# Expert choice and row scatters of a two-layer decoder in four groups instead of three, and a copy of turned rows moved one slot

## The chip, the cores and the metric

One core of a Trainium2 chip runs the whole program in one launch. The metric is the device time of one execution in microseconds (us), the median of several runs.

## The reference, cut to what matters

Two decoder layers on x of 8 batches x 256 tokens x 256 columns, float32. Each layer is self-attention (or a memory layer), attention over a context, and a feed-forward part with experts:

```python
x = x + L0_attn(layernorm(x))                    # 16 heads, window of 64
x = x + L0_xattn(layernorm(x), ctx, ctx, mask)   # 16 heads
x = x + L0_ffn(layernorm(x))                     # 8 experts, 2 per token, capacity 256
x = x + L1_attn(layernorm(x))                    # a memory MLP per chunk of 64
x = x + L1_xattn(ctx, ctx, layernorm(x))         # 16 heads
x = x + L1_ffn(layernorm(x))                     # shared + 8 experts, 2 per token
```

In L0_ffn a router product gives 8 logits a token; softmax, ranking and a count over all earlier tokens give each of a token's two experts a row number, and tokens beyond an expert's capacity are dropped. So the numbering of a batch needs the counts of all batches before it, and an expert can only start when every row has been put in its place.

## The kernel before, in words

The program is written for five engines by hand: TensorE (PE), VectorE (DVE), ScalarE (ACT), GpSimd (POOL) and SyncE (SP, which issues DMAs). Each engine runs its own list in order, and semaphores make one wait for another.

**Slots.** `attention_*(engine, first)` runs both attentions of layer 0 as one stream of 16 batches (first = 0), and the context attention of layer 1 as a stream of 8 (first = 2). A batch has 16 heads, and a head is a slot: the loop `for s in slots(first)` runs on each engine, and each engine's part of slot s is written out in a fixed order. `due(first, s, offset)` tells which batch has a piece of work `offset` slots after its first slot. In a slot PE makes the scores of the head ten slots ahead (line 1076) and the transposed scores of the present head (1092, 1095); DVE takes the row maxima of the scores ahead (710, or 707 without a mask); ACT takes the exponential (1359); POOL adds its two halves (`add_halves`, 894) for the sums; every fourth slot PE attends four heads (`attend`, 1145, 1150). `normalise_heads` (728, 731, DVE), `project_out` (1166, PE) and `add_residual` (737, DVE) close a batch, 20 to 22 slots after its first. Below, z is the slot counted from the first slot of the second attention (s - 128); its last head is z = 127, and the lists go on to z = 151.

**Routing between the slots.** Once a batch of the second attention is closed, DVE takes the mean and the inverse root of the variance of its tokens by groups of batches (`moments`, `group_root`, line 678, by GROUPS and ROOTS). ACT normalises its rows (`normalise_rows`, 410), PE turns them (`row_transposes`, 422), ACT copies them from PSUM (`keep_rows_transposed`, 429), PE makes the router product (`router_logits`, 437) and DVE copies the logits (443). For batch b this is done in the slots z = 16b + 44, 47, 48, 49 and 50, for b up to 5 (TOKENS); batches 6 and 7 follow after the last slot with scores. In the third attention the same five steps serve the second layer's router, in s = 16b + 44 to 50 for b up to 3. In slot 47 ACT's list is: exponential, q cast (1338); in slot 48: exponential, k cast (1338), copy of shift rows and their DMA (`copy_shifts`, 1350, 1352), and then the copy of line 429.

**Choice and scatter.** CHOICE groups the batches: (0, 4), (4, 6), (6, 8). For a group u, `choose` (DVE, parts 0 to 4, lines 460 to 476, with an exponential on ACT, 482) ranks the experts, `count_choice` (PE, 489, 490) counts them, `copy_counts` (DVE, 496, 497) and `place` (DVE, parts 0 to 2, 508 to 527) number the rows; line 525 writes the row numbers. `scatter` (POOL, 541) is an indirect DMA that sends the 128 rows of a tile, for one of its two choices, to `xe_rows` in memory: 32 of them in all, 4 a batch. POOL issues the first six in the slots z = 122 to 127, one a slot, each behind that slot's `add_halves`; the rest follow the attention in `experts_pool`, each group behind its wait for the row numbers.

**Experts.** `experts_sync` waits for all 32 scatters, loads the rows of the first expert (1573), and PE turns them (1512) and multiplies (1524, 1536).

PSUM banks are lent: bank 0 and 1 hold the scores, 2 and 3 the transposed scores, 4 and 5 the attended heads, 6 and 7 projections, turnings and shift rows. The diff's waits (`pe.wait_ge`) say when such a bank is free again.

## Time and profile before

| | before |
|---|---|
| median of 3 runs | 1806.16 us (1804.14 to 1809.3) |
| profiled execution | 1808.8 us |
| its span | 1807.1 us |
| mean granted clock of TensorE | 0.947 |
| PE busy | 1598.5 us (88%), 10381 instructions |
| DVE busy | 982.1 us (54%) |
| ACT busy | 694.7 us (38%) |
| POOL busy | 552.8 us (31%) |

The busy time of PE is near the span, so the stretches where PE stands still, and those where its granted clock is the lower of two levels, are what is left to read. The profile gives the clock as a share of full speed: 1.00 is 2.4 GHz, 0.50 is 1.2 GHz, and a value between them is a mean over a stretch. The first two attentions fill the span up to about 510 us, the experts follow from 549 to about 760 us, and the third attention lies between about 1410 and 1690 us. A line number in a profile row is that of the kernel; "idle before" in brackets is how long the engine stood still ahead of an instruction, and what ended it.

### The profile page before, as it was taken

To read this page: it belongs to the slowest core of one execution; us is meant where nothing else is said; L and a number is where in the kernel's file an instruction comes from. 1 tells how busy PE (TensorE), PEld (TensorE's weight loads), DVE (VectorE), ACT (ScalarE), POOL (GpSimd) and SP (SyncE) were. 2 spreads that over 40 slices of the span, in tenths; PEclk is the share of its full clock that TensorE was granted. 3 is DMA by queue.
4 is the path that set the end of the run, shared out by engine and by line. 5 is a ranking of instruction groups with operands and counts; after the bars stand their busy time and mean duration, and the time that the engine had idled before them with its cause. 6 is when DMAs were issued, how large, how long until landed. Compare 5 with 4: busy or idle time off the path is not lost.

```text
span 1807.1 us, 31231 instructions
## 1 busy us (share of the span) xinstructions
PE 1598.5 (88%) x10381; PEld 1220.8 (68%) x10413; DVE 982.1 (54%) x3297; ACT 694.7 (38%) x1677; POOL 552.8 (31%) x782
## 2 busy tenths in 40 slices
PE   4898999989738999959999999999997688888999
PEld 3666665555425666648889899899886455555887
DVE  6888788776741000126534444344453478778464
ACT  2555555454311211203334343343342355554422
POOL 3666555444371011121111120120100356553100
PEclk8999999998868999979999999999998799999999
DMA  7433432222122332340000000000000333120000
GB/s 162 125 102 99 120 100 64 63 54 60 48 79 92 119 126 83 125 149 1 1 1 1 2 1 1 2 1 1 1 1 0 84 101 88 47 67 2 12 19 18
DMA packets 140190, 100.26 MB, mean 55 GB/s; under 512 B 21878, under 2 KB 133555, under 8 KB 139776
## 3 DMA queue, kind: packets, MB, share of 16 engines
q1 hardware_dynamic: 131888, 89.54, 17.7%
q0 software_dynamic: 3072, 7.45, 1.1%
q10 hardware_dynamic: 5072, 1.26, 0.5%
q8 instruction: 87, 1.43, 0.3%
q14 instruction: 71, 0.58, 0.1%
HBM read 42.11 MB, written 18.91 MB: 34 GB/s over the span
## 4 chain that ended last, share of the span: by engine, by line
PE 54%; issue 20%; POOL 16%; DVE 5%; ACT 2%; DMA 1%; SPq 0%; POOLq 0%; DVEq 0%; ACTq 0%
POOL psums L894 12%; PE bank L1524 6%; PE bank L1536 6%; PE bank L1867 4%; PE bank L613 3%; PE bank L603 3%; PE bank L1930 3%; PE bank L1962 3%; PE bank L1905 2%; PE bank L1883 2%; PE bank L1960 2%; PE bank L1951 2%; PE bank L1903 2%; POOL q_part L888 2%; PE bank L1972 1%
## 5 line engine op out<-in xcount | busy, mean ns | idle before, releaser
L894 POOL TENSOR_TENSOR psums<-arena 128x256 f32<-128x256 f32 x384 | 283.7, 745 | 304.2 <-ACT arena L1359 301.0
L1359 ACT ACTIVATE arena<-bank 128x512 f32<-128x512 f32 (+1 forms) x384 | 212.6, 561 | 292.4 <-PE bank L1095 268.8
L1819 POOL TENSOR_TENSOR arena<-arena,ones 128x256 f32<-128x256 f32 x64 | 46.4, 725 | 458.1 <-ACT arena L2052 458.0
L1076 PE MATMUL bank<-arena 96*128 96x256 bf16 (+1 forms) x768 | 147.9, 277 | 34.9 <-DMA arena<-k_part 15.5
L1095 PE MATMUL bank<-arena 98*128 98x256 bf16 (+1 forms) x768 | 144.4, 270 | 4.7 <-DMA arena<-shift_rows 1.5
L1076 PEld LDWEIGHTS bank<-arena 96*128 96x128 bf16 x768 | 57.9, 101 | 111.2 <-issue 35.4
L710 DVE CUSTOM_DVE_ANT_0 masked<-bank,kmask 128x256 bf16<-128x256 f32 x256 | 96.8, 419 | 50.7 <-PE bank L1076 49.0
L1867 PE MATMUL bank<-ctxs,arena 128*128 128x256 f32 (+1 forms) x512 | 120.7, 360 | 0.2 <-issue 0.2
L1524 PE MATMUL bank<-oT,arena 128*128 128x512 f32 x256 | 114.0, 605 | 1.0 <-ACT oT L1548 1.0
L1536 PE MATMUL bank<-arena 128*128 128x256 f32 x512 | 112.6, 381 | 0.7 <-ACT arena L1555 0.7
L707 DVE TENSOR_REDUCE row_top<-bank 128x2 f32<-128x512 f32 x128 | 86.1, 684 | 47.6 <-PE bank L1076 46.4
L1677 DVE TENSOR_TENSOR arena<-bank,C 128x192 f32<-128x192 f32 x128 | 45.5, 356 | 116.4 <-PE bank L1893 113.6
L1536 PEld LDWEIGHTS bank<-arena 128*128 128x128 f32 x512 | 96.8, 190 | 14.8 <-ACT arena L1555 1.5
L1555 ACT ACTIVATE arena<-bank 128x512 f32<-128x512 f32 x64 | 38.2, 597 | 173.3 <-PE bank L1524 173.3
L1145 PE MATMUL bank<-arena,va 128*32 128x256 f32 (+1 forms) x1536 | 103.0, 389 | 0.0
L1095 PEld LDWEIGHTS bank<-arena 98*128 98x128 bf16 x768 | 76.3, 100 | 37.1 <-issue 3.8
L1867 PEld LDWEIGHTS bank<-ctxs,arena 128*128 128x128 f32 x512 | 90.8, 194 | 7.6 <-issue 0.6
L1502 POOL DMA_INDIRECT out_rows<-arena,target x32 | 31.1, 972 | 211.9 <-DVE arena L1478 187.2
L710 DVE CUSTOM_DVE_ANT_0 masked<-bank,band 128x192 bf16<-128x192 f32 x256 | 78.9, 350 | 29.9 <-PE bank L1076 29.0
L1524 PEld LDWEIGHTS bank<-oT,arena 128*128 128x128 f32 x256 | 49.7, 195 | 60.8 <-issue 59.0
L728 DVE RECIPROCAL inverse<-bank 128x256 f32<-128x256 f32 x48 | 84.0, 1751 | 4.7 <-PE bank L1150 4.6
L628 DVE SCALAR_TENSOR_TENSOR X<-bank,cf,X 128x256 f32<-128x256 f32 (+1 forms) x128 | 56.0, 479 | 52.5 <-PE bank L613 51.6
(337 smaller groups left out, 3521.7 us busy)
## 6 DMA issues: line engine op xcount, KB each, us to landing
arena<-k_part SPq DMA_DIRECT2D x288, 64.0 KB, 2.4
arena<-q_part SPq DMA_DIRECT2D x282, 64.0 KB, 2.4
arena<-in_L_ffn_w SPq DMA_DIRECT2D x16, 1024.0 KB, 7.7
xe_rows<-arena SPq DMA_DIRECT2D x16, 257.0 KB, 4.1
arena<-xe_rows SPq DMA_DIRECT2D x16, 257.0 KB, 8.7
out_rows<-arena SPq DMA_DIRECT2D x16, 256.0 KB, 4.1
ctxs<-in_ctx SPq DMA_DIRECT2D x16, 256.0 KB, 3.0
arena<-in_L_attn_w_kv SPq DMA_DIRECT2D x2, 1024.0 KB, 4.9
```

Source lines behind the costliest of these rows:

```text
L628: ins = nc.vector.scalar_tensor_tensor(X[:, b * TJ + j, :], bank[3 + e % 3][:, j * D:(j + 1) * D], cf[:, b * TJ + j, e:e + 1], X[:, b * TJ ...
L707: nc.vector.reduce_max(row_top[:, i, :], src[:, 0:TJ * cols].rearrange("p (j k) -> p j k", j=TJ), AX.X).then_inc(s_mx, 1)
L710: last = nc.vector.tensor_tensor_reduce(masked[:, i % 2, j, 0:cols], src[:, j * cols:(j + 1) * cols], mask[:, j, 0:cols], 1.0, -3.0e38, AL ...
L728: nc.vector.reciprocal(inverse[:], bank[4 + f][:, S:2 * S]).then_inc(s_rc, 1)
L894: nc.gpsimd.tensor_tensor(psums[:, i % 8, :], probsT[:, i % 8, 0, :], probsT[:, i % 8, 1, :], ALU.add).then_inc(s_ps, 1)
L1076: last = nc.tensor.matmul(bank[i % 2][:, j * cols:(j + 1) * cols], qS[0:STACK, g % 2, head_of(i), j * P:(j + 1) * P], kS[0:STACK, g % 2, h ...
L1095: last = nc.tensor.matmul(to[:, k * cols:(k + 1) * cols], kS[0:SHIFTED, g % 2, head_of(i), k * P:(k + 1) * P], qS[0:SHIFTED, g % 2, head_o ...
L1145: nc.tensor.matmul(bank[4 + f][32 * c:32 * c + 32, span(cols, k)], va[:, g % 2, k, 4 * f + c, HD * s:HD * s + 32], probsT[:, (4 * r + c) % ...
L1359: nc.scalar.activation(to, frm, ACT.Exp).then_inc(s_ex, 1)
L1524: last = nc.tensor.matmul(bank[2 + f % 2][:], w1[:, r, k, f * P:(f + 1) * P], xeT[:, k, :], start=k == 0, stop=k == DH - 1)
L1536: last = nc.tensor.matmul(bank[4 + c // 2][:, (c % 2) * D:(c % 2 + 1) * D], hT[:, f, c * P:(c + 1) * P], w2[:, r, f, :], start=f == 0, sto ...
L1867: last = nc.tensor.matmul(to[:, 0:cols], w[:, k, :], x_[:, k, S - cols:S], start=k == 0, stop=k == DH - 1)
```

## The change

The choice is made in four groups of 3, 2, 2 and 1 batches, and each group has its own slots. Batches 5 and 6 are normalised, turned and multiplied within the second attention's last slots; batch 7 has a group of moments of its own. The first group's 12 scatters are issued in every second slot from z = 104 to 126, the other three groups' after the slots. In all attentions, ACT's copy of the turned rows moves from slot 16b + 48 to 16b + 47, the slot of the turning. Two waits of PE for the copied counts and for the last copy move with the banks that they guard. The diff, cut to its core:

```diff
@@ -157,7 +157,7 @@
-        CHOICE = ((0, 4), (4, 6), (6, 8))
+        CHOICE = ((0, 3), (3, 5), (5, 7), (7, 8))
         chosen, total, before, prefix = ([sb(f"{n}{u}", [P, TOPK, TJ * (hi - lo), E]) for u, (lo, hi) in enumerate(CHOICE)]
@@ -351,10 +351,11 @@
         STREAM = {0: 2 * B, 2: B}
-        GROUPS = ((0, 1), (1, B), (0, B // 2), (B // 2, B), (0, 2), (2, 4), (4, 6), (6, 8), (0, 2), (2, 4), (4, 8))
-        GROUP_NORM = (0, 0, 1, 1, 2, 2, 2, 2, 5, 5, 5)
+        GROUPS = ((0, 1), (1, B), (0, B // 2), (B // 2, B), (0, 2), (2, 4), (4, 6), (6, 7), (7, 8),
+                  (0, 2), (2, 4), (4, 8))
+        GROUP_NORM = (0, 0, 1, 1, 2, 2, 2, 2, 2, 5, 5, 5)
         FROM = {0: 0, 1: 0, 2: B, 5: 2 * B}
-        ROOTS = {0: (2, 3, 4, 5, 6, 7), 2: (8, 9, 10)}
+        ROOTS = {0: (2, 3, 4, 5, 6, 7, 8), 2: (9, 10, 11)}
         LAST = B * 2 + B - 1
@@ -391,8 +392,8 @@
         EXPS = len(CHOICE)
-        TOKENS = {0: (B * H, 6), 2: (0, 4)}
-        ROOTED = ((5, 5, 6, 6, 7, 7, 8, 8), (9, 9, 10, 10, 11, 11, 11, 11))
+        TOKENS = {0: (B * H, 5), 2: (0, 4)}
+        ROOTED = ((5, 5, 6, 6, 7, 7, 8, 9), (10, 10, 11, 11, 12, 12, 12, 12))
@@ -824,29 +825,38 @@
                         number_tokens(dve)
-                    for part, at_ in enumerate((99, 101, 102, 103, 109)):
+                    for part, at_ in enumerate((83, 85, 86, 87, 93)):
                         if z == at_:
                             choose(dve, 0, part)
-                    if z == 115:
+                    if z == 99:
                         copy_counts(dve, 0, bank[7][:, 64:])
-                    if 116 <= z < 119:
-                        place(dve, 0, z - 116)
-                    for part, at_ in enumerate((130, 131, 131, 133, 133)):
+                    if 100 <= z < 103:
+                        place(dve, 0, z - 100)
+                    for part, at_ in enumerate((115, 117, 118, 119, 119)):
                         if z == at_:
                             choose(dve, 1, part)
-                    if z == 140:
-                        copy_counts(dve, 1, bank[7])
+                    if z == 121:
+                        copy_counts(dve, 1, bank[0])
+                    if 121 <= z < 124:
+                        place(dve, 1, z - 121)
+                    if z in (123, 129):
+                        copy_logits(dve, 0, 5 + (z - 123) // 6, bank[1])
+                    for part, at_ in enumerate((129, 130, 130, 131, 131)):
+                        if z == at_:
+                            choose(dve, 2, part)
+                    if z == 133:
+                        copy_counts(dve, 2, bank[0])
                         for part in range(3):
-                            place(dve, 1, part)
-                    if z in (142, 143):
-                        copy_logits(dve, 0, z - 136, bank[2 + z % 2])
+                            place(dve, 2, part)
+                    if z == 142:
+                        copy_logits(dve, 0, 7, bank[2])
                     if z == 144:
                         for part in range(5):
-                            choose(dve, 2, part)
+                            choose(dve, 3, part)
                     if z == 145:
-                        copy_counts(dve, 2, bank[4])
+                        copy_counts(dve, 3, bank[4])
                         for part in range(3):
-                            place(dve, 2, part)
+                            place(dve, 3, part)
                 if first:
@@ -910,13 +920,13 @@
                 else:
-                    if s == B * H + 122:
+                    z = s - B * H
+                    if z == 104:
                         pool.wait_ge(s_zd, 16 * 16)
                         pool.wait_ge(s_row, 1)
-                    if B * H + 122 <= s < B * H + 128:
-                        i = s - B * H - 122
-                        scatter(pool, i // TOPK, i % TOPK)
+                    if z in range(104, 128, 2):
+                        scatter(pool, (z - 104) // 2 // TOPK, (z - 104) // 2 % TOPK)
@@ -1054,6 +1064,8 @@
                     pe.wait_ge(s_lgc, g - B - 3)
+                    if g == 2 * B - 1:
+                        pe.wait_ge(s_cc, 2)
                 if g >= 2 * B + 4:
@@ -1124,7 +1136,6 @@
                         pe.wait_ge(s_lgc, 5)
-                        pe.wait_ge(s_cc, 2)
                 for j in range(TJ):
@@ -1154,8 +1165,6 @@
                 L = g // B
-                if g == 2 * B - 1:
-                    pe.wait_ge(t_k, 6)
                 pe.wait_ge(s_on, 2 * (g + 1))
@@ -1240,21 +1249,33 @@
                     z = s - B * H
-                    if z == 114:
-                        pe.wait_ge(s_lgc, 5)
+                    if z == 98:
+                        pe.wait_ge(s_lgc, 4)
                         count_choice(pe, 0, bank[7][:, 64:])
-                    if z == 134:
+                    if z == 119:
+                        pe.wait_ge(s_mx, H * 2 * B)
+                        row_transposes(pe, 0, 5, bank[1])
+                    if z == 120:
+                        count_choice(pe, 1, bank[0])
+                    if z == 122:
+                        pe.wait_ge(t_k, 6)
+                        router_logits(pe, 0, 5, bank[1])
+                    if z == 125:
+                        pe.wait_ge(s_cc, 4)
+                        row_transposes(pe, 0, 6, bank[0])
+                    if z == 127:
                         pe.wait_ge(s_lgc, 6)
-                        count_choice(pe, 1, bank[7])
+                        router_logits(pe, 0, 6, bank[1])
+                    if z == 132:
+                        count_choice(pe, 2, bank[0])
                     if z == 140:
-                        pe.wait_ge(s_mx, H * 2 * B)
+                        pe.wait_ge(s_lgc, 7)
+                        row_transposes(pe, 0, 7, bank[1])
+                    if z == 142:
                         pe.wait_ge(s_ex, H * 2 * B)
-                        for b in (6, 7):
-                            row_transposes(pe, 0, b, bank[b % 2])
-                    if z in (142, 143):
-                        router_logits(pe, 0, z - 136, bank[2 + z % 2])
+                        router_logits(pe, 0, 7, bank[2])
                     if z == 145:
-                        count_choice(pe, 2, bank[4])
+                        count_choice(pe, 3, bank[4])
                 if first:
@@ -1411,22 +1432,19 @@
                         normalise_rows(act, first // 2, b)
-                    if s == lo + H * b + 48:
+                    if s == lo + H * b + 47:
                         keep_rows_transposed(act, first // 2, b, bank[6])
                     z = s - B * H
-                    if z == 100:
-                        exp_of_choice(act, 0)
-                    if z == 131:
-                        exp_of_choice(act, 1)
-                    if z == 140:
-                        for b in (6, 7):
+                    for u, at_ in enumerate((84, 116, 129, 144)):
+                        if z == at_:
+                            exp_of_choice(act, u)
+                    for b, at_ in ((5, 112), (6, 124), (7, 140)):
+                        if z == at_:
                             normalise_rows(act, 0, b)
-                    if z == 141:
-                        for b in (6, 7):
+                    for b, at_ in ((5, 119), (6, 125), (7, 140)):
+                        if z == at_:
                             keep_rows_transposed(act, 0, b, bank[b % 2])
-                    if z == 144:
-                        exp_of_choice(act, 2)
                 if first:
@@ -1490,8 +1508,8 @@
                     pool.wait_ge(s_row, u + 1)
-                for i in range(TJ * lo * TOPK if u else 6, TJ * hi * TOPK):
-                    scatter(pool, i // TOPK, i % TOPK)
+                    for i in range(TJ * lo * TOPK, TJ * hi * TOPK):
+                        scatter(pool, i // TOPK, i % TOPK)
```

## Rows read from the trace of the kernel before

**Rows 1.** Windows: two batches without, four with routing (stretch, us, busy of each engine, PEclk, DMA)

```profile
259.85:316.27 56.42, 52.54 (x440) 33.55 (x449) 48.52 (x192) 30.69 (x63) 31.24 (x38) 1.00 0.27 67
316.27:450.11 133.84, 120.63 (x928) 76.76 (x945) 97.02 (x375) 68.14 (x138) 62.70 (x76) 0.91 0.23 58
```

**Rows 2.** Timeline of PE in one routing batch (start us, us, instruction, idle before)

```profile
369.08 0.66 PE L422 MATMUL bank<-ident,arena 128*128 128x128 f32 x4
...
370.67 0.38 PE L1095 MATMUL bank<-arena 98*128 98x256 bf16 x2
373.21 1.53 PE L437 MATMUL bank<-router,xr 128*128 128x8 f32 x8 [2.16 <-ACT xr L429]
374.60 0.59 PE L1076 MATMUL bank<-arena 96*128 96x256 bf16 x2
...
385.61 0.38 PE L1076 MATMUL bank<-arena 96*128 96x256 bf16 x2
```

**Rows 3.** Line 437 (router product) on PE: what its waits ended on, us and times

```profile
  ACT xr L429: 11.3, 6
  ACT arena L429: 9.9, 4
```

**Rows 4.** Timeline of ACT in the same batch

```profile
369.47 0.61 ACT L1338 CAST q_part<-qT 128x512 bf16<-128x512 f32 x1
...
371.82 0.62 ACTq L1352 DMA_DIRECT2D arena<-shift_rows  x1
372.48 0.58 ACT L429 COPY xr<-bank 128x512 f32<-128x512 f32 x1 [0.70 <-ACT shift_rows L1350]
```

**Rows 5.** Windows of the third attention: one batch without, four with routing

```profile
1470.86:1499.78 28.92, 24.90 (x209) 16.02 (x209) 20.97 (x36) 15.47 (x33) 15.60 (x19) 0.94 0.38 102
1499.78:1621.69 121.91, 105.48 (x880) 68.31 (x880) 94.37 (x181) 67.57 (x137) 68.10 (x80) 0.93 0.26 64
```

**Rows 6.** Timeline of PE in the third attention

```profile
1482.61 0.39 PE L1095 MATMUL bank<-arena 98*128 98x256 bf16 x2 [1.53 <-DMA arena<-shift_rows]
...
1518.87 0.38 PE L1095 MATMUL bank<-arena 98*128 98x256 bf16 x2
```

**Rows 7.** Timeline of ACT in the third attention

```profile
1518.52 0.62 ACT L1338 CAST q_part<-qT 128x512 bf16<-128x512 f32 x1
```

**Rows 8.** Timeline of PE at the end of the second attention

```profile
474.54 1.03 PE L437 MATMUL bank<-router,xr 128*128 128x8 f32 x8 [1.70 <-ACT xr L429]
...
506.49 0.94 PE L1150 MATMUL bank<-psums,which 128*32 128x256 f32 x8 [3.23 <-POOL psums L894]
...
549.40 1.94 PE L1512 MATMUL bank<-ident,arena 128*128 128x128 f32 x8 [19.07 <-DMA arena<-xe_rows]
```

**Rows 9.** Timeline of DVE at the end of the second attention

```profile
502.29 0.17 DVE L443 COPY logits<-bank 128x16 f32<-128x16 f32 x1 [4.36 <-PE bank L437]
...
507.53 1.76 DVE L728 RECIPROCAL inverse<-bank 128x256 f32<-128x256 f32 x1 [2.26 <-PE bank L1150]
...
513.69 0.69 DVE L737 TENSOR_TENSOR X<-X,bank 128x512 f32<-128x512 f32 x1 [2.27 <-issue]
...
525.13 0.17 DVE L443 COPY logits<-bank 128x16 f32<-128x16 f32 x1 [1.46 <-PE bank L437]
...
528.90 0.27 DVE L476 TENSOR_SCALAR chosen<-rank 128x32 f32<-128x32 f32 x2
...
533.55 0.17 DVE L525 CAST row<-slot 128x8 uint32<-128x8 f32 x1
```

**Rows 10.** Line 541, the scatters (durations ns min/median/max, first and last start; waits)

```profile
L541 POOL DMA_INDIRECT xe_rows<-arena,row x32: 967/972/1205, 496.8 to 543.5; - x32
...
  issue: 8.3, 30
```

**Rows 11.** Timeline of POOL: a scatter among the additions of line 894

```profile
504.68 0.99 POOL L541 DMA_INDIRECT xe_rows<-arena,row  x1 [0.17 <-issue]
505.69 0.75 POOL L894 TENSOR_TENSOR psums<-arena 128x256 f32<-128x256 f32 x1
```

## The prediction

> **What bounds the kernel now.** I read the windows first, cut at the starts of the output projection (line 1166), because one batch of the second attention is one such period. Two batches before any routing work take 56.42 us with TensorE (PE) busy 52.54 us at a granted clock of 1.00, so a slot of the 32 takes 1.76 us and PE sets the pace; the four batches that each route one earlier batch take 133.84 us at 0.91 [rows 1]. Then I read PE's timeline inside one of the four. PE turns the rows at 369.08, works until 371.05 (370.67 and 0.38), stands still for 2.16 us until ScalarE (ACT) has copied the turned rows, and starts the router product at 373.21. After the stall the same score product that takes 0.38 us at 385.61 takes 0.59 us: the clock has fallen to its lower level, 1.2 GHz, after the standstill [rows 2]. The list of waits of line 437 says that this repeats: six waits of 11.3 us in all in the second attention, four of 9.9 us in the third [rows 3]. ACT's timeline shows why: it is free of its q cast at 370.08 (369.47 and 0.61), but makes the copy in the next slot, behind an exponential, a k cast, the shift rows and their DMA issue, at 372.48 [rows 4].
>
> The third attention shows the same: its batch without routing takes 28.92 us at 0.94, the four with it 121.91 us at 0.93 [rows 5]. There PE's arrival at the product and the end of ACT's q cast stand closer together [rows 6, 7].
>
> Last I read the end of the second attention. PE waits 1.70 us for the last copy inside the loop, 3.23 us for GpSimd's (POOL's) probability sums, and 19.07 us before the experts begin at 549.40 [rows 8]. That last wait is a chain: the residual of the last batch at 513.69 on VectorE (DVE), the choice that begins with the copy of the logits at 525.13, its row numbers at 533.55 [rows 9], and then eight scatters to 544.4 [rows 10]. Here POOL and DVE set the time, one after the other.
>
> **The change, part by part.** The sum is made against the profiled execution, 1808.8 us (span 1807.1 and 1.7 outside it). That is 2.6 us above the median of the runs, 1806.2, to which I apply the difference.
>
> *A, the copy one slot earlier, second attention.* Batches 0 to 3 lie in the four batches of the window. The copy now follows the q cast: from 370.08 it ends near 370.7, before PE wants it at 371.05 [rows 2, 4]. The exponential and the shift rows queued behind it on ACT come about 0.3 us later; PE meets the next of them two slots on, after the router product, so I cost that at nothing. If PE had no such work left, 0.3 us a batch would show, 1.2 us in all. Without the stall a pair of batches should take its 56.42 us plus the routing work, 0.66 for the turning and 1.03 for a product at full clock [rows 2, 8]: two pairs plus four times 1.7 us are 119.6 us, and 133.84 less that is **14.2 us** [rows 1]. Bounds: nothing, if the stall only changes its name, and 20.6 us, if the four stalls go, 2.16 us each as in rows 2, with all that the lower clock cost (0.91 means 24 us at half speed, so at most 12 lost, 3.0 a stall). I take the middle value because it keeps the small DVE waits that batches without routing show. DVE is busy 97.0 of 133.84 us, so 24 us a batch, and does not yet bind at 30.
>
> *C, the same copy in the third attention.* There the cast before it ends at 1519.14 [rows 7], so the copy ends at 1519.7, 0.5 us after PE wants it (1518.87 and 0.38) [rows 6]: of each stall some 0.5 us stays. The batch without routing holds a wait of 1.53 us for a DMA of shift rows [rows 6] and, at 0.94, at most 1.7 us of lost clock [rows 5]; without both it is 25.7 us, with routing 27.4, four times that 109.6, which leaves 12.3 us, less 2.0 for what stays: **10.3 us**. Bounds: nothing (four times 28.92 plus 1.7 is already 122.5 us) and 18.4 (9.9 us of stalls and 8.5 us of clock).
>
> *B, the end of the second attention.* Part one is the stall of batch 4, **1.7 us** [rows 8]. Part two is the stretch to the last residual. The scatters of the first group move from six successive slots and the time after them to every second slot from 104 to 126, and the additions of line 894 of these slots queue behind them on POOL, as they do behind the wait for the first row numbers, now in slot 104 (DVE writes them in slot 102, so they should be there). The 3.23 us for which PE waited on POOL should shrink [rows 8]. Against that, DVE gets a fourth choice and a fifth root and must finish the choice of batches 5 and 6 ahead of the last normalising of heads, some 4.0 us (525.13 to 529.17 in the last group of before, which has the same width). DVE has idle time there, 4.36 and 2.26 us [rows 9]. From 3.2 us won to 4.0 us lost: I take 0, as both are of one size. New on PE and ACT is a wait of the turning of batch 6 for its normalising; the last exponentials stand behind it, and it lies in this bound. SP's queue is not touched; the scatters' DMAs run earlier, in a stretch where the DMA engines are busy 0.23 of the time [rows 1].
>
> Part three is the chain after the residual. Only batch 7 is left in it. The second router product and its wait go: 1.46 and 0.17 us [rows 9]. Two of four moments go, too little to count. The choice (4.0 us) and the numbering (529.17 to 533.72) work on half the columns and with one running addition instead of three: I estimate 1.4 us from them, between 0 and 2. Four scatters instead of eight remain; one takes 0.972 us and 8.3/30 us of issue [rows 10], so 5.0 us. That is **8.0 us**, if the 16 scatters of the two middle groups are out by then: they need 20 us after the last addition, which now ends at 506.4 [rows 11], so 526.5, and the last rows come at 533.7 less 3.0, 530.7. If they are late, each costs 1.25 us. B is 9.7 us, between 0 and 15.
>
> The sum is 14.2 + 10.3 + 9.7 = 34.2 us. The experts begin earlier by what A and B give and take as long as before; 1806.2 less 34.2 is **1772 us**.
>
> **Rivals.** *The stall changes its name.* With 5 us less a batch DVE's row maxima or the shifts come last instead, and the waits still drop the clock. For it: DVE is busy 48.52 of 56.42 us in the two batches without routing [rows 1]. Against it: they ran at 1.00. Half of A and C would come, with B: 1784 us. *The end gives nothing.* DVE, with its extra group, is late with the last normalising, and the shorter chain only makes that good: B is 1.7, and the time 1780 us. *The copy is not what PE waits for.* If the product starts no sooner because ACT cannot get to the copy in its new slot either, A and C are nothing: 1796 us. Against it: the end of the cast in rows 4.
>
> *POOL falls behind (the slower end).* The first group's scatters now stand among the additions, and each group of heads needs four additions. Now a scatter there takes 0.99 us with 0.17 of issue, an addition 0.75 [rows 11]: 2.7 us for two slots, which last 3.5. From a scatter of some 1.8 us PE starts to wait; at some 3.4 us each of the seven groups of heads in slots 106 to 130 would wait as at 506.49, 3.23 us, and lose 3.0 us more at the lower clock: 7 x 6.2 = 43 us, more than the gain, and 1815 us. Against it: in the six scatters beside a working DVE the longest took 1.2 us, the median of all is 0.97 [rows 10]. A page of the Trainium skill speaks for this rival: "SBUF — State Buffer", section "A bandwidth-pool intuition that's wrong (but worth ruling out)", says that GpSimd cannot write DMA descriptors while VectorE holds the port pair that they share, and that a DMA of some 620 ns took some 3100 ns under a copy; with scatters of that length, an estimate, two slots would last 1.25 us too long, and with the falls of the clock the gain would be about used up, near 1808 us. The trace does not agree with that figure for this mix of VectorE work: 0.99 against 0.97 us.
>
> **How the numbers follow.** Forecast 0.60; name change 0.17; end gives nothing 0.12; copy not the cause 0.06; POOL behind 0.05. The range reaches from 1754 us, just inside all upper bounds together (20.6, 18.4 and 15, 54 us, 1752), to 1791 us, which takes in the second and third case with a margin for their unknown terms; about 1 in 8 is left out, the fourth and fifth case most of all. A measurement of this kernel can tell 0.3%, 5.4 us, from no change. The first four cases are faster by more, and of the fourth and the fifth a part falls short of it: 0.92; within 0.3%: 0.04; slower: 0.04.
>
> **What would show it.** A: line 437 on PE has no wait above 0.5 us for line 429 in the second attention, the granted clock of its batches 9 to 12 is 0.98 or more, and the four periods take about 120 us. C: waits of about 0.5 us there, four periods near 112 us. B: the stretch from the last residual (line 737) to the experts' first turning shrinks from 35.7 us (513.69 to 549.40) to about 27.7; four scatters follow the last row numbers, and no scatter lasts over 1.3 us. The forecast is wrong if the waits of line 437 stay, if DVE's row maxima take their place with a clock near 0.9, or if the last normalising of heads waits for DVE by more than 4 us.

## The result and the profile after

The changed kernel takes 1784.68 us, the median of its runs (1777.85 to 1785.1), against 1805.15 us for the kernel before beside it (1799.38 to 1809.3): a ratio of 0.9877, 95% interval [0.9851, 0.9903]. That is 20.5 us won, and 34.2 were forecast. The profiled execution after took 1785.1 us, with a span of 1783.4.

I cut its trace where the one before was cut: at the starts of the output projection (line 1175 now), at the last residual (line 738) and at the experts' first turning (line 1530). The windows of after are the four batches with routing, the last of the four by itself, the stretch to the last residual, the stretch from there to the experts, and the four batches of the third attention. The columns are those of [rows 1].

```profile
318.08:440.12 122.04, 112.47 (x949) 72.78 (x949) 102.43 (x388) 68.04 (x138) 62.52 (x76) 1.00 0.25 63
...
406.43:440.12 33.69, 29.22 (x241) 18.52 (x241) 25.90 (x98) 16.89 (x35) 15.64 (x19) 1.00 0.22 53
...
440.12:505.53 65.41, 49.33 (x380) 27.98 (x380) 53.55 (x207) 22.19 (x44) 39.28 (x47) 0.83 0.23 77
505.53:532.95 27.42, 3.99 (x16) 3.45 (x17) 9.32 (x47) 3.38 (x6) 11.83 (x13) 0.50 0.21 68
...
1480.06:1598.03 117.97, 105.81 (x881) 68.63 (x881) 94.54 (x181) 67.33 (x137) 67.99 (x80) 0.93 0.27 68
```

The four batches fell from 133.84 to 122.04 us and run at a granted clock of 1.00 instead of 0.91 [rows 1], but the fourth of them takes 33.69 us. The stretch to the last residual grew from 63.58 us (450.11 to 513.69) to 65.41. The way from the residual to the experts fell from 35.71 to 27.42 us. The third attention fell from 121.91 to 117.97 us, still at 0.93 [rows 5].

Where PE still waits is told by its waits in the four batches, then in the stretch to the last residual, then in the third attention (us in total, times, longest).

```profile
PE bank L438 <- ACT shift_rows L1371: 3.1, 4, 0.8
PE bank L1088 <- DVE row_top L711: 1.6, 2, 1.0
PE bank L490 <- DVE logits L444: 1.4, 1, 1.4
...
PE bank L423 <- ACT arena L411: 4.4, 1, 4.4
PE bank L1088 <- DVE row_top L711: 4.0, 4, 3.0
PE bank L1175 <- DVE oT L732: 3.5, 2, 2.0
PE bank L490 <- DVE chosen L477: 3.3, 2, 3.0
...
PE bank L438 <- ACT shift_rows L1371: 6.0, 4, 1.7
```

The router product (line 438 now) still waits, though no longer for the copy of the turned rows: what it waits for is named differently, ACT's copy of the shift rows at line 1371. The timelines of PE and ACT in the fourth batch show how.

```profile
429.24 0.38 PE L1107 MATMUL bank<-arena 98*128 98x256 bf16 x2
430.43 1.06 PE L438 MATMUL bank<-router,xr 128*128 128x8 f32 x8 [0.81 <-ACT shift_rows L1371]
431.34 0.38 PE L1088 MATMUL bank<-arena 96*128 96x256 bf16 x2
431.56 0.38 PE L1104 MATMUL bank<-kmaskT,identb 128*128 128x512 bf16 x1
431.78 0.38 PE L1107 MATMUL bank<-arena 98*128 98x256 bf16 x2
433.53 0.46 PE L490 MATMUL bank<-chosen,earlier 128*128 128x96 f32 x2 [1.37 <-DVE logits L444]
```

```profile
428.04 0.61 ACT L1359 CAST q_part<-qT 128x512 bf16<-128x512 f32 x1
428.55 0.59 ACT L430 COPY xr<-bank 128x512 f32<-128x512 f32 x1
429.03 0.61 ACT L1380 ACTIVATE arena<-bank 128x512 f32<-128x512 f32 x1
429.51 0.63 ACT L1359 CAST k_part<-kT 128x512 bf16<-128x512 f32 x1
430.02 0.36 ACT L1371 CAST shift_rows<-bank 8x256 bf16<-8x256 f32 x1
```

The copy of the turned rows (line 430) ends at 429.14, before PE is through at 429.62: that part came as forecast. But the product writes into bank 7, from which ACT still has to take the shift rows, and ACT reaches them at 430.02, behind an exponential and the k cast. In the third attention the same wait is 1.66 and 1.35 us in turn.

The end shows a new wait. On DVE, between the steps of the root of batch 6 (line 679), lie the copied counts and the numbering of the second group (lines 497 to 521); ACT's normalising of batch 6 and PE's turning wait for that root. DVE first, then ACT, then PE:

```profile
479.50 0.17 DVE L679 TENSOR_SCALAR var_eps<-mv 128x2 f32<-128x2 f32 x1
...
481.47 1.58 DVE L511 COPY before<-run 128x16 f32<-128x16 f32 x1
483.08 0.59 DVE L513 TENSOR_TENSOR before<-before,total 128x16 f32<-128x16 f32 x3
...
487.78 0.16 DVE L679 SCALAR_TENSOR_TENSOR shifted_mean<-mv,rstd 128x2 f32<-128x2 f32 x1
```

```profile
487.98 1.09 ACT L411 ACTIVATE arena<-X,shifted_mean,rstd 128x256 f32<-128x256 f32 x2 [3.31 <-DVE shifted_mean L679]
```

```profile
489.21 1.09 PE L423 MATMUL bank<-ident,arena 128*128 128x128 f32 x4 [4.37 <-ACT arena L411]
```

In the last batch a root takes 2.9 us from its first step to its last (507.32 to 510.22); here it takes 8.4 us (479.50 to 487.94).

The chain behind the residual is the one forecast, for the rows of [rows 9, 10]: residual, logits, chosen, row numbers on DVE, then the last of the scatters.

```profile
505.53 0.69 DVE L738 TENSOR_TENSOR X<-X,bank 128x512 f32<-128x512 f32 x1
...
515.29 0.17 DVE L444 COPY logits<-bank 128x16 f32<-128x16 f32 x1 [5.08 <-PE bank L438]
...
522.26 0.17 DVE L526 CAST row<-slot 128x4 uint32<-128x4 f32 x1
```

```profile
L542 POOL DMA_INDIRECT xe_rows<-arena,row x32: 967/972/1206, 449.0 to 527.1; - x32
```

### The profile page after: what moved, and what is told of

It is laid out like the page before. It is cut to its first block, busy times and chain, and to the rows that moved or that the text cites. A ratio compares the mean times of both kernels' runs of the same rounds, so it can differ in the third digit from the quotient of the medians.

```text
span 1783.4 us, 31317 instructions
## 1 busy us (share of the span) xinstructions
PE 1590.7 (89%) x10417; PEld 1215.6 (68%) x10417; DVE 993.2 (56%) x3337; ACT 694.9 (39%) x1678; POOL 552.9 (31%) x782
## 3 DMA queue, kind: packets, MB, share of 16 engines
q1 hardware_dynamic: 131888, 89.54, 17.9%
q10 hardware_dynamic: 5072, 1.26, 0.5%
## 4 chain that ended last, share of the span: by engine, by line
PE 55%; issue 6%; DVE 6%; POOL 5%; ACT 2%; DMA 1%; DVEq 0%; SPq 0%; POOLq 0%; ACTq 0%
PE bank L1542 6%; PE bank L1554 6%; PE bank L1885 5%; PE bank L614 3%; PE bank L604 3%; PE bank L1948 3%; PE bank L1980 3%; POOL psums L904 3%; PE bank L1923 2%; PE bank L1901 2%; PE bank L1978 2%; PE bank L1969 2%; PE bank L1921 2%; PE bank L1990 1%; PE bank L1910 1%
```

## The experiments

All times are compared with the kernel before. The table holds the stretches of each profiled execution, cut as above, with the median time and ratio. "To residual" begins where the four batches of the second attention end; in brackets behind it stand the granted clock of that stretch and the time in it for which PE is not busy, since both differ from run to run.

| kernel | four batches, 2nd att. | to residual (clock; PE not busy) | to experts | four batches, 3rd att. | median us | ratio, interval |
|---|---|---|---|---|---|---|
| before | 133.84 | 63.58 (0.84; 16.2) | 35.71 | 121.91 | 1805.15 | 1 |
| after | 122.04 | 65.41 (0.83; 16.1) | 27.42 | 117.97 | 1784.68 | 0.9877 [0.9851, 0.9903] |
| e1 copy alone | 119.05 | 60.41 (0.86; 15.5) | 35.74 | 120.22 | 1787.99 | 0.9900 [0.9874, 0.9927] |
| e2 choice alone | 137.02 | 69.22 (0.83; 17.9) | 27.34 | 122.06 | 1807.78 | 1.0011 [0.9998, 1.0023] |
| e3 numbering behind the root | 126.87 | 60.64 (0.92; 16.3) | 27.50 | 121.68 | 1782.86 | 0.9875 [0.9847, 0.9904] |
| e4 product a slot later | 119.59 | 64.44 (0.87; 17.4) | 27.48 | 112.82 | 1776.84 | 0.9847 [0.9823, 0.9871] |
| e5 e3 and e4 | 121.00 | 60.29 (0.92; 16.2) | 27.41 | 110.82 | 1770.94 | 0.9809 [0.9792, 0.9826] |
| e6 e5, first numbering moved | 121.18 | 63.49 (0.87; 16.6) | 27.52 | 112.83 | 1774.07 | 0.9822 [0.9806, 0.9839] |
| e7 copy path, old choice | 116.04 | 62.62 (0.78; 14.3) | 35.89 | 111.94 | 1776.17 | 0.9821 [0.9805, 0.9837] |
| e8 scatters in every slot | 123.58 | 66.37 (0.86; 17.7) | 27.62 | 120.20 | 1784.31 | 0.9875 [0.9846, 0.9903] |
| e9 e7, VectorE work late | 116.01 | 61.96 (0.87; 17.6) | 35.64 | 112.71 | 1777.66 | 0.9848 [0.9830, 0.9866] |
| e10 e7, VectorE work early | 116.03 | 57.98 (0.89; 15.1) | 35.96 | 111.76 | 1783.32 | 0.9880 [0.9861, 0.9900] |
| e11 three groups, last of one | 115.99 | 62.68 (0.87; 15.8) | 28.71 | 111.99 | 1774.44 | 0.9830 [0.9814, 0.9846] |
| e12 first choice late | 115.36 | 67.04 (0.85; 16.8) | 28.82 | 111.96 | 1774.90 | 0.9827 [0.9805, 0.9850] |

**e1, the copy alone.** The kernel before with one edit:

```diff
-                    if s == lo + H * b + 48:
+                    if s == lo + H * b + 47:
                         keep_rows_transposed(act, first // 2, b, bank[6])
```

> The kernel before with one line changed: ScalarE keeps the turned rows in slot 47 of a batch and not in 48. Theory (the copy carries most of the gain, and the new choice costs the fourth routing batch of the second attention what it lost): the four periods of the output projection with routing take 29 to 30 us each as the first three did after the change, and none 33.7, so about 16 us less than 133.8 in all; the third attention gives 4 to 6 us; the end from 486 us on stays as before. Time about 1783 us, ratio 0.988. Rival (the copy only moves the wait to VectorE's row maxima): not more than 8 us less, ratio 0.996 or more.

The copy alone gives 1.0%, most of the 1.2% that the change gives. The theory held for the second attention, but for one batch of 30.66 us at a clock of 0.94; the third gave 1.7 us and not 4 to 6. The waits in the four batches are those of after, for the shift rows and not for the copy:

```profile
PE bank L437 <- ACT shift_rows L1350: 3.1, 4, 0.8
```

**e2, the choice alone.** The changed kernel with the copy back in slot 48:

```diff
-                    if s == lo + H * b + 47:
+                    if s == lo + H * b + 48:
                         keep_rows_transposed(act, first // 2, b, bank[6])
```

> The changed kernel with the copy back in slot 48, so that only the four groups and the scatters are new. Theory: the chain from the last residual to the experts is 8 us shorter, the stretch ahead of the last residual about 4 us longer, and the stalls of 2.2 us and the half clock are back in both attentions; time 1800 to 1804 us, ratio 0.997 to 1.000. Rival (the end is worth what was forecast, 9.7 us, and the copy less than thought): 1795 us, ratio 0.994 or less.

It gives nothing. The way from the residual to the experts is 8.4 us shorter, but the four batches lose 3.2 us and the stretch to the residual 5.6 us, 8.8 in all; the theory had 4 us of that, and so a time of 1800 to 1804 us. The old wait is back whole:

```profile
PE bank L438 <- ACT xr L430: 8.7, 4, 2.2
```

**e3, the numbering behind the root.** The changed kernel, with the numbering of the second group behind the root of batch 6:

```diff
-                    if 121 <= z < 124:
-                        place(dve, 1, z - 121)
+                    if 125 <= z < 128:
+                        place(dve, 1, z - 125)
```

> The changed kernel with the numbering of the second group on VectorE in slots 125 to 127 and not in 121 to 123, where it stands between the steps of batch 6's inverse root. Theory (TensorE's 4.37 us in front of the turning of batch 6 are VectorE's numbering in the middle of the root): that wait falls below 1.5 us and the last residual comes 2 to 4 us sooner; time 2 to 4 us below the changed kernel, about 1781 us. Rival (VectorE has the same work to do before the last normalising of heads, so the order in it does not matter): the wait of 4.37 goes and comes back in front of the last choice or the last projection; time as after the change, 1784 us.

The turning of batch 6 now waits 0.94 us instead of 4.37, and the stretch to the residual is 4.8 us shorter; but PE's count of the third group (line 490) waits 5.0 us instead of 2.98 for the choice, as the rival had it, and the total can't be told from that of after. The time for which PE is not busy in the stretch did not fall (16.3 us, in after 16.1): what is shorter is PE's busy time, 44.37 us at a clock of 0.92 against 49.33 at 0.83. So the 4.8 us are not shown to be the price of the numbering. Its profile is of the slowest of its six runs, 1790.36 us, and has other losses that the edit can't cause, in the four batches (126.87 us) and the third attention (121.68): of them below.

**e4, the product one slot later.** The changed kernel with the product in slot 50; what follows the product moves with it:

```diff
-                    if s == lo + H * b + 50:
+                    if s == lo + H * b + 51:
                         copy_logits(dve, first // 2, b, bank[7])
...
-                    if s == lo + H * b + 49:
+                    if s == lo + H * b + 50:
...
-                    if z == 98:
+                    if z == 99:
```

> The changed kernel with the router product in slot 50 and not in 49, the copy of its logits in 51, and the first group's count in 99. Theory (what is left of the wait of line 438, 0.8 us in the second and 1.35 to 1.66 us in the third attention, is the wait for the copy of the shift rows that frees bank 7, and it costs time and clock): line 438 waits less than 0.2 us, the third attention's granted clock rises, and the four periods there take 27 to 28 us and not 29.5; the second attention gains 2 to 3 us. Time about 1775 us, ratio 0.983. Rival (a wait so short is filled by others): the waits appear at scores and row maxima, and the time stays at 1784 us, ratio 0.988.

The theory held. The product starts without a wait in the second attention, and the third attention's four batches take 112.82 us at a clock of 0.97; only the wait there, 0.36 us and still for the shift rows, is above the 0.2 that was expected. On PE's timeline, the fourth batch:

```profile
427.08 0.38 PE L1107 MATMUL bank<-arena 98*128 98x256 bf16 x2
427.60 1.06 PE L438 MATMUL bank<-router,xr 128*128 128x8 f32 x8
```

**e5, both.** The edits of e3 and e4 together.

> The changed kernel with the two edits of e3 and e4 together: router product one slot later, and the numbering of the second group behind the root of batch 6 (slots 125 to 127). Theory (the two waits lie in different stretches, so their gains add): the four routing periods of the second attention about 119.6 us as in e4, the stretch to the last residual 60 to 61 us as in e3 instead of 64.4, and the time 1772 to 1774 us, ratio 0.982 to 0.983. Rival (the wait of batch 6's turning only moves to the count of the third group, L490, which was 5.0 us in e3 against 2.98): the stretch to the last residual stays within 1 us of 64.4 us, and the time within 2 us of e4, ratio 0.984 to 0.985.

The stretch to the residual came out as the theory had it, the four batches 1.4 us above e4's, with one batch at a clock of 0.95. e5 has the lowest median of all kernels here; its interval just meets that of e4. The wait at line 490 is 5.0 us here too, so the rival's shift of the wait is there. PE is not busy for 16.2 us of the stretch, against 17.4 in e4; the rest of the 4.2 us goes with a clock of 0.92 against 0.87.

**e6, the first numbering moved.** e5, with the numbering of the first group out of the slots of normalising and residual:

```diff
-                    if 100 <= z < 103:
-                        place(dve, 0, z - 100)
+                    for part, at_ in enumerate((103, 110, 111)):
+                        if z == at_:
+                            place(dve, 0, part)
```

(Its scatters begin in slot 112 instead of 104.)

> e5 with the numbering of the first group taken out of slots 100 to 102, where normalising and residual of a batch lie, into slots 103, 110 and 111, and its twelve scatters eight slots later. Theory (in the fourth period DVE is the engine without idle time, and the numbering there makes TensorE wait 2.99 us for the last normalising of the attention): the fourth period falls from 31.95 us (e4) to under 30.5, the wait of L1088 near the end of that period falls below 1 us, no period after it grows by more than 0.5 us, and the time is 1 to 2 us below e5. Rival (VectorE has the same work in either place, and TensorE waits for it a period later instead): the fourth period loses about 2 us and the stretch to the last residual takes it on; the time is that of e5 within 1 us. Any scatter among the slots stays near 0.99 us and no engine waits for one.

Neither held as it stood. The theory fell: the fourth batch takes 33.56 us (33.38 in e5), and the time is 3.1 us above e5's, which the intervals can't tell from none. The rival was right that the move wins no time, but the fourth batch did not give up the 2 us that it named. The wait of 2.99 us lies behind that batch, not in it, and became waits of 1.88, 1.00, 1.26 and 1.31 us at the same instruction (line 1089 here), at the same place and further on. The stretch to the residual, with the late numbering of e5, takes 63.49 us at a clock of 0.87, which is close to e4's 64.44 at 0.87.

**e7, the copy path with the old choice.** The kernel before with the copy in slot 47, the product in 50, the copy of logits in 51, the count of the first group in 115 and the first steps of the second choice in 131 and 132.

```diff
-                    if s == lo + H * b + 49:
+                    if s == lo + H * b + 50:
...
-                    if s == lo + H * b + 48:
+                    if s == lo + H * b + 47:
```

> The kernel before with its old choice in three groups, and only the copy path mended: the copy one slot earlier, the router product one slot later, and what must follow the product (copy of logits, first part of the second choice, count of the first group) one slot later too. Theory (the copy path alone carries more than the whole change; the choice in four groups takes back what it gives): waits of L438 under 0.5 us in both attentions, four routing periods of the second attention 117 to 119 us, third attention as in e4 (113 to 118 us), experts' first turning 35.7 us behind the last residual as before; time 1778 to 1784 us, ratio 0.985 to 0.988, so as fast as the changed kernel. Rival (once the copy path is mended the choice gives its 8 us, since what it took back was laid on the copy path's waits): the time stays at that of the copy alone, 1786 to 1790 us, and e4, which has both, is 10 us or more below it.

It went beyond the theory: 0.9821, below the whole change (its interval and that of after don't meet), with the choice untouched. Windows of its four batches, its stretch to the residual and its way to the experts:

```profile
317.52:433.56 116.04, 109.92 (x929) 72.67 (x945) 99.09 (x375) 68.50 (x139) 62.77 (x77) 1.00 0.26 65
433.56:496.18 62.62, 48.35 (x360) 27.07 (x367) 42.04 (x157) 19.51 (x39) 30.46 (x38) 0.78 0.20 64
496.18:532.07 35.89, 6.99 (x33) 6.27 (x32) 14.41 (x70) 4.96 (x9) 20.58 (x22) 0.55 0.26 86
```

Beside after: the choice in four groups lays 11.5 us more of DVE's work, in 50 more instructions, into the stretch to the residual (53.55 against 42.04 us), 3.3 us more into the four batches, and takes 5.1 us out of the way to the experts. That led to the next theory: that it is this work that costs.

**e8, scatters in every slot.** The changed kernel, its first twelve scatters in slots 104 to 115:

```diff
-                    if z in range(104, 128, 2):
-                        scatter(pool, (z - 104) // 2 // TOPK, (z - 104) // 2 % TOPK)
+                    if z in range(104, 116):
+                        scatter(pool, (z - 104) // TOPK, (z - 104) % TOPK)
```

> The changed kernel with its first twelve scatters in successive slots (104 to 115) instead of every second one. Theory (POOL's descriptors do not suffer beside VectorE here, and nothing waits for POOL): each scatter 0.9 to 1.3 us, no wait of TensorE, VectorE or ScalarE on POOL above 0.3 us, time within 0.2% of the changed kernel. Rival (POOL's scatters hold back VectorE when they stand close, which is why every second slot is used): VectorE's operations in slots 104 to 115 grow, TensorE waits for row maxima there, and the time is 3 us or more above the changed kernel.

No difference that the times can show: the interval is that of after to within 0.0005. The spacing to every second slot is worth nothing measurable where the scatters begin in slot 104.

**e9 and e10, VectorE's work by itself.** e7 with 40 additions that nothing uses, in slots 112 to 131, or in slots 40 to 59 of the first attention:

```diff
+                    if 112 <= z < 132:
+                        for _ in range(2):
+                            step(dve, nc.vector.tensor_tensor(ballast[:], ballast[:], ballast[:], ALU.add))
```

> e7 (old choice in three groups, copy path mended) with 40 small additions on VectorE (128x64, each in the read-and-add chain that the numbering uses, some 0.23 us each, 9 to 11 us in all) in slots 112 to 131, two in each. They compute nothing that is used. The choice in four groups laid 11 us more of VectorE's work beside the attention than e7 has, so this puts a price on that alone. Theory (VectorE's work there delays TensorE by half its length or more): the stretch from the start of the fourth routing period's end to the last residual grows from 62.6 us to 67 to 72 us, time 1781 to 1786 us. Rival (what the new choice costs comes of its waits between engines, and VectorE has the room): the stretch stays within 2 us of 62.6 us, time within 3 us of e7's 1776.

> e7 with the same 40 additions in slots 40 to 59 of the first attention instead, where no choice runs and VectorE is busy some 80 per cent of the time (25.1 us of 30 in e7's third such stretch). Theory (VectorE is late there too, since it has little room): the periods of these slots grow by 3 to 7 us of 9 to 11 laid in. Rival (TensorE is the bound there, at 27 to 28 us busy of 30): they grow by less than 2 us, and the time stays within 3 us of e7's 1776.

The additions took 14.1 us of DVE in e9 and 13.3 in e10. In e9 the stretch to the residual did not grow (window of e9, 13.9 us more DVE than in e7), and the time is 1.5 us above e7's, as the rival had it. In e10 the two batches grew from 49.75 us in e7 to 58.05 (windows of e10), more than the 3 to 7 us of the theory, and the time went to 1783.32 us.

```profile
432.44:494.40 61.96, 44.33 (x360) 24.95 (x367) 55.90 (x196) 19.49 (x39) 31.21 (x39) 0.87 0.20 66
```

```profile
101.94:133.27 31.33, 26.08 (x224) 17.09 (x224) 29.21 (x108) 14.40 (x33) 15.34 (x19) 0.89 0.37 99
133.27:159.99 26.72, 23.54 (x225) 16.07 (x225) 25.32 (x100) 13.69 (x31) 15.88 (x19) 1.00 0.31 84
...
439.63:497.61 57.98, 42.90 (x360) 24.68 (x367) 42.11 (x156) 19.52 (x39) 30.43 (x38) 0.89 0.21 68
```

So my theory fell for the end of the attention, where DVE has room for such work, and held where PE is close to DVE. The last row is a caution: the stretch from 439.63 is the same code as e7's from 433.56, and takes 57.98 us at a granted clock of 0.89 against 62.62 at 0.78. PE is not busy for 14.3 us in e7's and 15.1 in e10's, so the difference is PE's busy time at two clocks. A single profile of this stretch is uncertain by some 4.6 us at least, and e9's price lies between 0 and about 4 of 14 us: PE is not busy for 17.6 us there, 2.5 to 3.3 more than in e10 and e7. By the medians it is 1.5 us.

**e11, three groups, the last of one.** e5 with other groups; the first is chosen, counted and numbered in slots 99 to 118, its scatters follow from 120:

```diff
-        CHOICE = ((0, 3), (3, 5), (5, 7), (7, 8))
+        CHOICE = ((0, 4), (4, 7), (7, 8))
```

> e5 with the choice in three groups of four, three and one batches instead of four groups of three, two, two and one: the first group's choice lies where the kernel before has it (slots 99 to 118), its sixteen scatters follow in slots 120 to 135, and the second group (batches 4 to 6) is chosen in slots 129 to 133. The last group is of one batch as in the changed kernel. Theory (a group costs VectorE some 26 small instructions, 6.3 us, however few batches it has, and beside the attention half or more of that is lost): VectorE's choice work falls from 31 us to 24 to 26 us, the stretch from the start of the four routing periods to the last residual falls from 181.3 us (e5) to 176 to 179 us, the experts still begin 27.4 us behind the residual, time 1765 to 1769 us, ratio 0.977 to 0.980. Rival (the second group, now of three batches, lands nearer to the end and TensorE waits for it there; what a group costs VectorE is hidden): the stretch stays within 1.5 us of 181.3 us or grows, time 1770 to 1775 us.

Up to the experts' start the theory held: 178.67 us from the start of the four batches to the residual. But the scatters, sixteen of them from slot 120 and all later ones in one unbroken row on POOL, end late: the experts begin 28.71 us behind the residual, and in the attention PE waits for POOL again:

```profile
PE bank L1153 <- POOL psums L897: 4.3, 1, 4.3
```

By its time, 1774.44 us, it can't be told from e5, e7 or e12. In its profile the stretch from the experts' first turning to the first output projection of the third attention takes 925.9 us, where after takes 920.7, in code that the edit does not touch.

**e12, the first choice late.** e5 with the first group's choice in slots 99 to 109, its count in 115, its numbering in 116 to 118 and its scatters in 120 to 131.

```diff
-                    for part, at_ in enumerate((83, 85, 86, 87, 93)):
+                    for part, at_ in enumerate((99, 101, 102, 103, 109)):
...
-                    if 100 <= z < 103:
-                        place(dve, 0, z - 100)
+                    if 116 <= z < 119:
+                        place(dve, 0, z - 116)
```

> e5 with the choice of the first group (still three batches) put back to the slots that the kernel before uses for its first group (99 to 109, count in 115, numbering 116 to 118, scatters in 120 to 131), and all else of e5 kept. Theory (what the change takes back in the four routing periods of the second attention, 116.0 us in e7 and 119.6 to 122.0 us with the choice in four groups, comes from the place of the first group's choice alone, in slots 83 to 102, where normalising, residual and row maxima leave VectorE no room; extra work in slots 112 to 131 costs nothing, as in e9): the four periods return to 115.5 to 116.5 us, the stretch to the last residual stays at 60 to 62 us, the experts begin 27.4 us behind it, time 1764 to 1769 us, ratio 0.977 to 0.980. Rival (the choice costs the same wherever it lies): what the four periods win the stretch to the last residual loses, 64 us or more, and the time stays at 1770 to 1774 us.

It came as the rival had it, with a time 0.9 us above its range. The four batches are at 115.36 us, and the stretch to the residual takes back what they won. Of these 6.7 us only 0.6 are time for which PE is not busy; the rest is PE's busy time, at a clock of 0.85 against 0.92 in e5. Windows of e12 (four batches, to the residual, to the experts):

```profile
317.68:433.04 115.36, 110.82 (x945) 72.67 (x945) 98.46 (x375) 67.74 (x138) 62.45 (x76) 1.00 0.26 65
433.04:500.08 67.04, 50.19 (x384) 29.19 (x384) 58.09 (x220) 22.03 (x44) 33.66 (x41) 0.85 0.21 66
500.08:528.90 28.82, 4.00 (x17) 3.46 (x17) 9.45 (x47) 3.38 (x6) 17.85 (x19) 0.55 0.28 94
```

## Why the prediction held, and where it missed

The time lies in the range, with 20.5 us of the 34.2 forecast. It is that of the rival "the stall changes its name", 1784 us, but by luck: the rival took half of A and C and all of B (7.1, 5.2 and 9.7 us), and the profiles show 11.8, 3.9 and, for the two stretches of B together, 6.5 us.

**A, copy in the second attention (14.2 us).** The copy did leave the path, and the clock came back to 0.99 or more, with 14.8 us won in e1 (133.84 to 119.05). But a step failed: the shift rows, of which the forecast says that PE meets them "after the router product", are what the product itself waits for next, 0.76 to 0.81 us in each batch. The trace of before had the row, which ends at 371.79, 0.74 us after PE wants the product at 371.05:

```profile
371.43 0.36 ACT L1350 CAST shift_rows<-bank 8x256 bf16<-8x256 f32 x1
```

That the size came out all the same is luck. Without any wait at the product, in e7, the four batches take 116.04 us and not the 119.6 of the sum, 17.8 us less than before: the routing work, added at its full length, fits in part into time for which PE was not busy (3.9 us in the two batches without routing [rows 1], 2.6 in the first two of e7's four), and this made up for the wait that stayed. In the changed kernel 11.8 us are left, since the four batches take 3.0 us more than in e1; the fourth, where the first group is counted and numbered, takes 33.70 us against 29.15.

**C, copy in the third attention (10.3 us).** This step failed by its own term, "of each stall some 0.5 us stays". What stays is 1.66 and 1.35 us, since the product also waits for ACT to empty the bank of the shift rows, which I did not look for: behind the wait that ended last, another ended just before it. In before the shift rows end at 1520.40, 1.15 us after PE wants the product at 1519.25, and the copy, now ahead of them on ACT, puts them off further:

```profile
1520.04 0.36 ACT L1350 CAST shift_rows<-bank 8x256 bf16<-8x256 f32 x1
```

The term fits the copy alone: in the changed kernel it ends at 1499.90 (line 430, 1499.32 and 0.58), 0.36 us after PE is free at 1499.54. The clock stayed at 0.93. e1 won 1.7 us here, after 3.9. With the product a slot later, waits of 0.36 us for the shift rows stay, and 9.1 us (e4) to 11.1 us (e5) come, about the 10.3 that were forecast, by an edit that this change does not make. So the rival "the stall changes its name" was right here: it named the shifts, though not that the product waits for them. By the forecast's own sign, that the waits of line 437 stay, it was wrong here.

**B, part three (8.0 us).** Right, in its parts too: 8.3 us (35.71 to 27.42). From the residual to the row numbers it takes 16.73 us and not 19.86, 3.1 us less where 3.0 were forecast; from there to the experts 10.69 us and not 15.85, 5.2 less where four scatters were to give 5.0. Four scatters follow the last row numbers.

**B, part one (1.7 us).** The wait of batch 4 fell from 1.70 to 0.24 us.

**B, part two (taken as 0, between 3.2 won and 4.0 lost).** This step failed most. With the copy moved in both kernels the choice costs 3.0 us in the four batches and 5.0 in the stretch to the residual (after against e1), or 3.2 and 5.6 (e2 against before): 8.0 to 8.8 us, all that part three gives. I had bounded it by the last choice alone, and had costed the first group's choice, moved into slots 83 to 102 beside row maxima and normalising, at nothing. The rival "the end gives nothing" was right in its outcome: the choice in four groups is worth nothing as it stands (1.0011 [0.9998, 1.0023] by itself).

Mended as in e5 it still wins nothing that the runs can tell: e5 is 5.2 us below e7, which has the old choice, and their intervals overlap.

What the 8 us are is shown in part. In the four batches PE is not busy for 2.1 us more than in e1, and busy 0.9 us more. In the stretch to the residual PE is not busy for 16.1 us in after and 15.5 in e1: little of the 5.0 us is waiting, though the waits have other names. PE is busy 49.33 us and not 44.88. About 2.0 us of this are the turning and the product of batch 6 (1.09 us at 489.21 and 0.95 at 494.04 in after), which the change only moves ahead of the residual; the sum counted them as saved at the end and did not add them here. The rest goes with a lower clock, 0.83 against 0.86; this division is read from two profiles and was not tried by itself. The numbering between the steps of a root makes PE wait 4.37 us, but its move brings the wait back at line 490 (e3, e5), and the time for which PE is not busy falls by at most 1.2 us. Moving the first group's numbering or choice wins no time (e6, e12), and DVE's busy time at the end costs 0 to 4 us of 14 (e9). What sets the clock of this stretch, 0.78 to 0.92 in these profiles, is open, and its differences are as large as these prices.

**POOL falls behind (0.05).** It did not. The longest scatter takes 1.206 us, the median 0.972, no wait of PE on POOL is left in the stretch, and e8 packs the scatters without loss. The figure of the Trainium skill ("SBUF — State Buffer", section "A bandwidth-pool intuition that's wrong (but worth ruling out)"), 3100 ns for a DMA of GpSimd beside VectorE's copy, was not met by any scatter's instruction on POOL here. What the rival names does exist for later scatters: those from slot 120 make PE wait 4.3 us in e11 and 2.1 in e12, and the chain behind the residual is 1.3 to 1.4 us longer in both. So the early choice of the first group, which costs the four batches 4.2 to 5.6 us (e4 and e5 against e12), frees POOL for the end.

The sum by stretches of the two profiles, in us: 11.8 won in the four batches, 1.8 lost to the residual, 8.3 won to the experts, 3.9 won in the third attention; together 22.2 of the 23.7 by which the spans differ.

## What to carry to other kernels

When a wait is removed, look up every semaphore that the waiting instruction waits for, and when each would have been ready without the one that came last: the next one sets what is left, and here a slot's shift of the consumer, with no work saved, was worth more (e7 against e1, ratios 0.9821 and 0.9900) than the whole regrouping (e2, 1.0011). Work that is taken from a serial end and laid beside a busy stage need not be hidden there: add it to the engine that sets the pace in the place where it lands, and look for steps of chains that others wait for. Beside the length of a stretch note its clock and the time for which the engine is not busy, before a difference is put down to a wait. And change one part at a time: two parts, of which one gave all the gain, looked like one good change.

## What the runs showed of the hardware

The clock fell after some standstills of PE and not after others. With four waits of about 2.2 us in the four batches, the granted clock is 0.91 [rows 1, 3]; with waits of 0.76 to 0.81 us in their place it is 1.00 in after, 0.99 in e1 and e8, and 0.96 in e3, with the same waits. In the third attention waits of 1.66 and 1.35 us go with 0.93, the same as waits of 2.4 to 2.6 us before.

What the clock does in code that no edit touched differs between executions by several us: the last stretch of the second attention of e7 and e10 as shown, and e11's stretch from the experts to the third attention, 5 us longer than that of after. A change of a few us in this kernel can't be read from one profile, and the stretches of the table are to be read with that.

Small VectorE instructions are not of one length. The same 128x64 addition took 0.213 to 0.718 us in e9, median 0.226, and up to 1.078 us in e10 (durations in ns: min, median, max):

```profile
L832 DVE TENSOR_TENSOR ballast<-ballast x40: 213/226/718, 456.2 to 487.7; 128x64 f32<-128x64 f32 x40
```

```profile
L832 DVE TENSOR_TENSOR ballast<-ballast x40: 207/225/1078, 108.2 to 146.3; 128x64 f32<-128x64 f32 x40
```

In after a 128x16 copy (line 511) takes 1.58 us at 481.47, while the same copy takes 0.17 us in the last group, where no attention runs. What lengthens them was not tried.
